# TensorE's waits put one each on earlier matmuls, 54 instructions less in its program

## The diff under test

The change touches TensorE's program alone. Waits that stood together ahead of a matmul are spread: each is put ahead of another, earlier matmul, so that it can be carried by it. The waits for `a_top`, `v_two` and `g_ext` move from the head of an item into the last output pair of the item before (or the last pair of the first item); `v_wh` moves to the last adapter chunk (c == C - 1); those for the logits and the comparison move into the matmuls of the same pair. What the matmuls compute, their number and their order stay.

```diff
--- before.py
+++ after.py
@@ -675,13 +675,10 @@
                 w_piece(n)
 
             def out_pair(b, j):
-                if b == 0 and j < 2:
-                    pe.wait_ge(v_m, NWB)
+                if j == 0 or (b, j) == (0, 1):
+                    pass
                 elif b < NB - 1:
                     pe.wait_ge(v_out, NP2 * b + j - 1)
-                elif j == 0:
-                    pe.wait_ge(v_two, NB)
-                    pe.wait_ge(v_wh, NB)
                 elif j == 3:
                     pe.wait_ge(v_w, NB)
                     pe.wait_ge(v_ahead, NB)
@@ -689,32 +686,35 @@
                     pe.wait_ge(v_out, NP2 * b + (j - 2 if j < 3 else j - 3))
                     if j == 1:
                         pe.wait_ge(v_part, 1)
-                if b == 0 and j == 0:
-                    pe.wait_ge(v_bw, 1)
                 if j == 0:
                     pe.wait_ge(v_whlo, b + 1)
+
+                ext_next = b + 2 if j == NP2 - 1 and b + 2 < NB else None
                 hi, lo = wh_hi[b % 2][:, :], wh_lo[b % 2][:, :]
                 for i in range(2):
                     o = slice((2 * j + i) * P, (2 * j + i + 1) * P)
                     out = out_bank(b, j)[:, i, :]
                     mm(out, bw_hi[:, o], hi, start=True, stop=False)
+                    if ext_next and i == 0:
+                        pe.wait_ge(a_top, ext_next)
+                    if ext_next and i == 1:
+                        pe.wait_ge(g_ext, ext_next + 1)
+                    if (b, j, i) == (NB - 2, NP2 - 1, 1):
+                        pe.wait_ge(v_two, NB)
                     mm(out, bw_hi[:, o], lo, start=False, stop=False)
+                    if ext_next and i == 0:
+                        pe.wait_ge(v_two, ext_next)
+                    if (b, j, i) == (NB - 2, NP2 - 1, 1):
+                        pe.wait_ge(v_wh, NB)
                     last = mm(out, bw_lo[:, o], hi, start=False, stop=True)
                     if i == 1 or b == NB - 1:
                         last.then_inc(t_out, 1)
                     elif (b, j) == (NB - 2, NP2 - 2):
                         last.then_inc(t_part, 1)
 
-            pe.wait_ge(v_glo, 3)
-            pe.wait_ge(a_ghi, 6)
-            pe.wait_ge(a_beats, 3)
-            pe.wait_ge(g_rest, 2)
+            pe.wait_ge(g_ext, 1)
             for b in range(NB):
 
-                pe.wait_ge(g_ext, b + 1)
-                if b >= 1:
-                    pe.wait_ge(a_top, b)
-                    pe.wait_ge(v_two, b)
                 for r in range(C // NGROUPS):
                     for g in range(NGROUPS):
                         c = r * NGROUPS + g
@@ -722,14 +722,14 @@
                             x_landed(pe, NQ * b + T * c // PIECE)
                         if b == 0 and c % 2 == 0:
                             pe.wait_ge(a_m, 3 * (c // 2 + 1))
+                        if c == C - 1 and b == 0:
+                            pe.wait_ge(v_m, NWB)
+                        if c == C - 1 and b >= 1:
+                            pe.wait_ge(v_wh, b)
                         last = mm(bank_e[g * GROUP:(g + 1) * GROUP, :], ext[b % 2][:, c, :], x_pair(b, c // 2)[:, c % 2, :],
                                   start=(r == 0), stop=(r == C // NGROUPS - 1))
                 last.then_inc(t_ext, 1)
 
-                if b >= 1:
-                    pe.wait_ge(v_wh, b)
-                else:
-                    pe.wait_ge(v_m, NWB)
                 for j in range(NP2):
                     g = NP2 * b + j
                     pe.wait_ge(v_xlo, g + 1)
@@ -737,24 +737,49 @@
                         c = 2 * j + i
                         hi, lo = x_hi[:, g % SRING, i, :], x_lo[:, g % SRING, i, :]
                         mm(bank_h, m_hi[:, c, :], hi, start=(c == 0), stop=False)
+
+                        if j == LOG_AT and i == 0:
+                            if b >= 1:
+                                pe.wait_ge(a_log, b)
+                            else:
+                                pe.wait_ge(a_ghi, 6)
+                        if j == LOG_AT and i == 1:
+                            pe.wait_ge(a_ehi, 2 * (b + 1))
+                        if j == COUNT_AT and i == 0:
+                            if b >= 1:
+                                pe.wait_ge(v_w, b)
+                            else:
+                                pe.wait_ge(a_beats, 3)
+                        if b == 0 and j == NP2 - 1 and i == 0:
+                            pe.wait_ge(a_top, 1)
                         mm(bank_h, m_hi[:, c, :], lo, start=False, stop=False)
+                        if j == LOG_AT and i == 0:
+                            if b >= 1:
+                                pe.wait_ge(v_ahead, b)
+                            else:
+                                pe.wait_ge(v_glo, 3)
+                        if b == 0 and j == LOG_AT and i == 1:
+                            pe.wait_ge(g_rest, 2)
+                        if b == 0 and j == NP2 - 1:
+                            if i == 0:
+                                pe.wait_ge(v_two, 1)
+                            else:
+                                pe.wait_ge(g_ext, 2)
+                        if b == 1 and j == 1 and i == 1:
+                            pe.wait_ge(v_bw, 1)
+                        if b >= 2 and j == 1 and i == 1:
+                            pe.wait_ge(v_out, NP2 * (b - 1) - 1)
                         last = mm(bank_h, m_lo[:, c, :], hi, start=False, stop=(c == C - 1))
                     last.then_inc(t_main, 1)
                     if j == LOG_AT:
 
-                        pe.wait_ge(a_ehi, 2 * (b + 1))
                         pe.wait_ge(v_elo, b + 1)
-                        if b >= 1:
-                            pe.wait_ge(a_log, b)
-                            pe.wait_ge(v_ahead, b)
                         mm(bank_l, g_st[:, b, 1, :], e_st[:, :], start=True, stop=True).then_inc(t_log, 1)
                         mm(bank_h, g_st[:, b, 0, :], e_st[:, :], start=False, stop=False).then_inc(t_stack, 1)
                     if b >= 1 and 1 <= j <= NP2 - HELD:
                         out_pair(b - 1, j - 1)
                     if j == COUNT_AT:
                         pe.wait_ge(v_ahead, b + 1)
-                        if b >= 1:
-                            pe.wait_ge(v_w, b)
                         mm(bank_r, beats[:, :], ahead[:, :], start=True, stop=True).then_inc(t_count, 1)
                 if b >= 1:
                     for j in range(NP2 - HELD, NP2):
```

## The computation

```python
# x (8, 512, 2048), W (2048, 2048); one adapter per batch item; 8 experts of rank 16
A, Bm = lora_As[adapter_mapping], lora_Bs[adapter_mapping]
y = einsum('bti,oi->bto', x, W) + b + einsum('btr,bro->bto', einsum('bti,bir->btr', x, A), Bm) * 2
logits = einsum('bsd,ed->bse', y, route_w)
topk_v, topk_idx = top_k(logits, 1)
route_weight = one_hot(topk_idx[..., 0], 8) * topk_v
h = einsum('bsd,erd->bser', y, A_ffn)
out = x + einsum('bser,eor->bso', route_weight[..., None] * h, Bw)
```

## Where the time went without the edit

| what | value |
|---|---|
| time, median of 3 runs | 286.64 us (286.08 to 286.69) |
| the profiled execution | 286.84 us, of it a span of 285.0 us |
| TensorE matmul busy | 277.5 us, 97% of the span |
| TensorE weight load busy | 220.2 us, 77% |
| VectorE, ScalarE, GpSimd busy | 200.0 us, 110.2 us, 14.9 us |
| granted TensorE clock | 0.998 of full speed |
| chain that ended last | TensorE 94%, DMA 2%, VectorE 1% of the span |
| instructions with a record | 4149 |

### One profiled run, no edit

The page is one execution under the profiler, slowest core; times in us unless marked ns, Lnnn a source line. Parts: engine busy times, 40 slices in busy tenths (PEclk is TensorE's granted clock), DMA queues, the critical chain, the costliest instruction groups (busy, mean ns, idle before and its releaser), DMA issues.

```text
span 285.0 us, 4149 instructions
## 1 busy us (share of the span) xinstructions
PE 277.5 (97%) x1602; PEld 220.2 (77%) x1602; DVE 200.0 (70%) x217; ACT 110.2 (39%) x151; POOL 14.9 (5%) x46
## 2 busy tenths in 40 slices
PE   8999999999999999999999999999999999999991
PEld 5899999997766885888588768857885887588780
DVE  0043100077598999699789969996997899696992
ACT  0001201197785542734274355427342743550000
POOL 7600030000000000000000000000000000000000
PEclk9999999999999999999999999999999999999999
DMA  7999999999991066859957993999499679507596
GB/s 233 413 405 395 399 412 411 377 397 416 420 420 49 39 258 225 363 158 394 415 216 273 420 385 141 366 404 373 143 396 404 239 245 427 215 18 312 203 396 252
DMA packets 18727, 88.52 MB, mean 311 GB/s; under 512 B 2314, under 2 KB 4498, under 8 KB 11154
## 3 DMA queue, kind: packets, MB, share of 16 engines
q1 hardware_dynamic: 15408, 83.70, 74.8%
q10 hardware_dynamic: 3298, 4.54, 4.4%
HBM read 54.60 MB, written 33.55 MB: 309 GB/s over the span
## 4 chain that ended last, share of the span: by engine, by line
PE 94%; DMA 2%; DVE 1%; SPq 0%; DVEq 0%; issue 0%
PE bank_out L631 15%; PE bank_eh L739 11%; PE bank_eh L740 10%; PE bank_eh L741 10%; PE bank_eh L725 10%; PE bank_out L700 9%; PE bank_out L702 9%; PE bank_out L701 9%; PE bank_rl L631 3%; PE bank_eh L631 2%; DMA w_ring<-W 2%; PE bank_rl L667 1%; DVE x_ring L615 1%; PE bank_rl L758 1%; PE bank_eh L751 1%; PE bank_rl L750 1%
## 5 line engine op out<-in xcount | busy, mean ns | idle before, releaser
L385 ACT ACTIVATE x_hi<-x_ring 128x1024 fp32r<-128x1024 f32 x64 | 67.3, 1061 | 54.2 <-PE bank_eh L741 53.8
L481 DVE TENSOR_TENSOR x_lo<-x_ring,x_hi 128x1024 fp32r<-128x1024 f32 x64 | 77.6, 1220 | 8.5 <-ACT x_hi L385 8.5
L570 DVE TENSOR_TENSOR x_ring<-bank_out,x_ring 128x1024 f32<-128x1024 f32 x55 | 67.0, 1217 | 2.9 <-PE bank_out L702 2.7
L739 PE MATMUL bank_eh<-x_hi,m_hi 128*128 128x512 f32 x128 | 50.7, 396 | 0.0
L740 PE MATMUL bank_eh<-x_lo,m_hi 128*128 128x512 f32 x128 | 49.9, 390 | 0.0
L741 PE MATMUL bank_eh<-x_hi,m_lo 128*128 128x512 f32 x128 | 49.8, 389 | 0.0
L700 PE MATMUL bank_out<-wh_hi,bw_hi 128*128 128x512 f32 x120 | 46.7, 389 | 0.0
L701 PE MATMUL bank_out<-wh_lo,bw_hi 128*128 128x512 f32 x120 | 46.7, 389 | 0.0
L702 PE MATMUL bank_out<-wh_hi,bw_lo 128*128 128x512 f32 x120 | 46.7, 389 | 0.0
L631 PE MATMUL bank_out<-pt,w_ring 128*128 128x136 f32 x288 | 34.6, 279 | 0.0
L631 PEld LDWEIGHTS bank_out<-pt,w_ring 128*128 128x128 f32 x288 | 33.9, 190 | 0.2 <-DMA w_ring<-W 0.2
(11 more groups left out here) (93 smaller groups left out, 208.4 us busy)
## 6 DMA issues: line engine op xcount, KB each, us to landing
x_ring<-xT SPq DMA_DIRECT2D x32, 1024.0 KB, 7.1
outT<-x_ring SPq DMA_DIRECT2D x26, 1024.0 KB, 4.8
w_ring<-W SPq DMA_DIRECT2D x28, 512.0 KB, 10.3
outT<-x_ring SPq DMA_DIRECT2D x7, 512.0 KB, 2.9
outT<-x_ring ACTq DMA_DIRECT2D x4, 512.0 KB, 3.7
w_ring<-W SPq DMA_DIRECT2D x6, 256.0 KB, 6.0
x_ring<-loraB ACTq DMA_DIRECT2D x8, 128.0 KB, 10.3
la<-loraA ACTq DMA_DIRECT2D x8, 128.0 KB, 13.3
```

Of the source, the lines that this page charges most:

```text
L385: act.activation(out, in_, ACT.Copy).then_inc(done, 1)
L481: dve.tensor_tensor(out, a, b, ALU.subtract).then_inc(done, 1)
L570: dve.tensor_tensor(x, out_bank(b, j)[:, :, :], x, ALU.add).then_inc(v_out, 1)
L739: mm(bank_h, m_hi[:, c, :], hi, start=(c == 0), stop=False)
```

## Expected

The prediction took TensorE to bound the kernel where the change acts; 286.64 us less 0.2 us for waits at the item joins gave 286.4 us, with a range of 285.7 to 286.9 us.

## Timing with the edit

Run time stayed within half a per cent, down by 0.35%.

The kernel takes 285.37 us, the median of 18 runs (284.86 to 286.08), against 286.38 us for the kernel before in the same jobs (18 runs, 285.75 to 286.92). The ratio is 0.9965, 95% interval 0.9956 to 0.9974: faster by 1.0 us. The profiled execution took 285.48 us, of it a span of 283.7 us.

What follows compares the result with a forecast made beforehand.

Steps and rivals of the forecast that it cites:

- TensorE bounds the kernel where the change acts, so the change can only gain the time that the separate waits take in TensorE's queue: TensorE, busy 97% of the span: waiting earlier delays nothing if producers are done, gaining only the separate wait instructions' time.
- Separate waits within an item are hidden: At an item's logits (L750), three separate waits hide behind queued matmuls; removing instructions at such places is worth nothing.
- At the joins of two items up to 1.5 us could be had, of which 0.2 us likely: Item joins: extra spaces of 0.09 and 0.10 us over eight items, upper bound 1.5 us, 0.2 us from waits.
- If the waits are what fills the space at the joins, about 285.3 us: Rival at item joins: TensorE's queue has run dry, waits fill the space; about 285.3 us, chance of faster 0.33.
- A moved wait may come before its producer is done, 0.1 us in each of eight items: Slower case: v_wh, or a_top and v_two, asked too early; some 0.1 us per item, 287.4 us, chance 0.08.

## Afterwards

### Why the prediction was wrong

The main cause: the kernel is faster by 1.0 us (ratio 0.9965, interval 0.9956 to 0.9974) because its TensorE program, 54 instructions shorter, ends before one more 16 KB block of instructions is fetched. In the kernel before, that block came at 273.8 us, among the last stores. It took 1.25 us of one DMA engine; from then on each 512 KB store landed in 3.5 to 3.9 us and not in 2.7 to 2.9 us, at the end the rate of one engine went on alone for some 1.7 us, and the program ends only when all stores have landed. From the last store's issue to the end it was 5.25 us before and 3.86 us after, a gain of 1.39 us. (The packets are recorded by queue and not by engine, so that it is the block's own engine that ends last is inferred, and why its lag at the end is longer than the block's 1.25 us is open.) Three runs bear it out: with the moved waits kept and 54 idle instructions put back the kernel took 286.78 us against 286.42 us for the kernel before, with 5.34 us behind the last store's issue; with no wait moved and 128 idle instructions more, so that the thirteenth block was fetched at 262.4 us, ahead of pauses in the queues, it took 285.53 us, with 3.86 us; and the kernel after with one wait put back, still without that block, had 3.85 us. The margin is small: in its trace the shortened program ends 11 TensorE records before the place where the block was fetched. The Trainium skill, "Runtime: NRT & Kernel Launch", section "Instruction fetch mechanics", says that an engine's sequencer fetches its program ahead in 16 KiB blocks of 256 instructions by its own DMA queue, and that crossing a block is mostly hidden. The trace agrees on the size (16,384 bytes, on average 252 instructions apart), and none of TensorE's waits is put down to a fetch. The thirteenth block was not hidden all the same: its 1.4 us fell on the stores.

- **TensorE bounds the kernel where the change acts, so the change can only gain the time that the separate waits take in TensorE's queue.** This is the step that failed. It held up to TensorE's last matmul, at 278.9 us, and left out the 6 us behind it, where the DMA sets the end. There instructions had a second price: they are data that the same DMA engines move. The trace of the kernel before had the sign, a block of instructions fetched among the last stores and a last store of 4.8 us, and no term of the sum was made of it: the end behind the last store stood at nothing and gave 1.39 us. The forecast was 286.4 us in a range of 285.7 to 286.9 us; the measured 285.37 us lies below it.
- **Separate waits within an item are hidden.** Right. From the third item on an item takes 26.2 us with them and without them.
- **At the joins of two items up to 1.5 us could be had, of which 0.2 us likely.** The caution was right and the 0.2 us was still too much: it measured nothing. (The bound counted eight joins; only seven items follow another, so with 7 x 0.09 and 8 x 0.10 us it would be 1.4 us.) The first adapter matmul begins 0.32 us behind its predecessor before and after, and the second main matmul 0.33 and 0.34 us behind the first. The space does not come from the waits; that it comes from the change between 32 and 128 weight columns was only argued.
- **If the waits are what fills the space at the joins, about 285.3 us.** That time was nearly met by luck, by another way than the one named. The joins did not shrink.
- **A moved wait may come before its producer is done, 0.1 us in each of eight items.** This happened, in another size: in one item only, the second, for 0.44 us. There VectorE has `wh` ready at 86.83 us, behind three splits of x, while the last adapter chunk, which now waits for it, is due before. With that wait alone back behind the adapter chunks the stretch went from 4.07 us to 3.64 us, and the kernel took 285.14 us.

The sum in the traces, from before to after: 0.3 us less in the opening, where a wait of 0.42 us for a weight load is missing after (but the starts of the first item vary by 0.9 us over the five traces, and it starts soonest, at 68.4 us, in one that has such a wait of 0.3 us, so this is put down to chance); 0.44 us more in the second item; 1.39 us less behind the last store. That makes 1.3 us, as the spans show (284.96 and 283.67 us). Without the opening it is 0.95 us, and the medians differ by 1.01 us.

### What to carry to other kernels

Follow the path past the last matmul: where stores end the kernel, look at what else the DMA moves among them (here the block came 11 us before the end), and compare the landing time of the last store with that of an ordinary one. In this kernel 54 instructions more or less in TensorE's program, even idle ones in the opening stage, decided whether a block was fetched among the last stores, and with 128 more it was fetched 11 us sooner; so a change of 0.3% in a kernel that ends on stores may be nothing else, and adding idle instructions early tests it in one run. When a wait is moved earlier to save an instruction, check in the trace for each iteration, the first ones above all, when its producer is done.

### What was not expected of the hardware

- One 16 KB instruction fetch, some 6 us ahead of the last store's issue (273.8 and 279.7 us), cost 1.4 us at the end: in the last 1.7 us of the transfers their rate was that of one DMA engine of 16 (16 to 33 GB/s). The stores kept the delay of the fetch over those 6 us, as the queues had no pause. The same fetch at 262.4 us delayed one store (4.2 us to landing against 2.6 us); the queues have pauses there, the next store landed in 2.7 us, and nothing was left of it at the end.
- TensorE ran 128 separate wait instructions more in its opening stage, 20 ahead of one group of eight matmul calls and 4 ahead of each of the 27 others, and the first item began at most 0.9 us later than in any other trace (69.3 us against 68.4 us at the least); with 54 more it began at 68.8 us, as in the kernel before.
